# The last layer's quantised context, moved from the opening to the first feed-forward network, in an eight-core transformer kernel

## The diff under test

The key and the value product of L3's cross-attention (and with them the rounding and the masking that follow) get a modelled earliest start of 95 us, which lies in L0's cross-attention and feed-forward network; before, they could start when their weights had landed. No computation is added, removed or altered. The scheduler then makes all engines' orders anew, with a changed table of corrections (about 60 of its entries; most belong to steps of the opening and of L0). So the order of other steps may change too, anywhere in the kernel.

```diff
 LEAD = {('load', 2): -46.5, ('load', 3): -49.0, ...
...
-        ('score', 'L0s', 0): -91.8, ('row_max', 'L0s', 0): -122.8, ('max_hi', 'L0s', 0): -101.7,
-        ('max_mid', 'L0s', 0): -96.7, ('turn_max', 'L0s', 0): 104.5, ('q_max', 'L0s', 0): -18.9,
+        ('score', 'L0s', 0): -91.8, ('row_max', 'L0s', 0): -107.1, ('max_hi', 'L0s', 0): -101.7,
+        ('max_mid', 'L0s', 0): -100.5, ('turn_max', 'L0s', 0): 104.5, ('q_max', 'L0s', 0): -10.2,
...
+QUANT_CONTEXT = 95.0
...
     def context_keys(start):
 
         for a in CROSS:
+            start = QUANT_CONTEXT if a in QUANT else start
             x = add("tensor", "context_k", a, start=start)
             if a in QUANT:
                 x = add("vector", "context_integers", a, after=[x])
```

More of the change, by code:

```diff
@@ L187 @@
 LEAD = {('load', 2): -46.5, ('load', 3): -49.0, ('load', 5): 122.6, ('load', 6): -69.5, ('load', 7): 4.3,
-        ('load', 8): 310.9, ('load', 9): -41.6, ('load', 10): 20.3, ('identity',): 15.5, ('center_vectors',): -240.7,
+        ('load', 8): 310.9, ('load', 9): -41.6, ('load', 10): 20.3, ('identity',): 10.2, ('center_vectors',): -230.7,
         ('vectors_centred',): -48.1, ('weight_mean', 'L1s'): -424.7, ('weight_centred', 'L1s'): -38.6,
[1 row of a table removed]
[1 row of a table added]
         ('weight_centred', 'L1'): -16.3, ('weight_mean', 'L2c'): -550.7, ('weight_centred', 'L2c'): 84.5,
         ('weight_mean', 'L0s'): 170.5, ('weight_centred', 'L0s'): 109.9, ('weight_mean', 'L0c'): -46.9,
[2 rows of a table removed]
[2 rows of a table added]
         ('fold_weight', 'L0c'): 35.6, ('fold_bias', 'L1c'): 21.8, ('fold_weight', 'L1c'): 20.4,
[1 row of a table removed]
[1 row of a table added]
         ('square', 'L0n1', 0): -123.5, ('variance', 'L0n1', 0): -228.7, ('normalise', 'L0n1', 0): -39.9,
[2 rows of a table removed]
[2 rows of a table added]
         ('to_k', 'L0s', 0): 7.7, ('part_hi', 'L0s', 0): 28.0, ('part_rest', 'L0s', 0): 18.3,
@@ L302 @@
         ('integers', 'L3c', 0): -75.1, ('cross_score', 'L3c', 0): -8.6, ('cross_max', 'L3c', 0): 40.8,
[6 rows of a table removed]
-        ('down', 'L3', 0): -0.9, ('ff_add', 'L3', 0): 11.7, ('store', 0, ('x_add', ('L3', 0))): 50.3,
[11 rows of a table removed]
-        ('store', 1, ('x_add', ('L3', 1))): 23.2}
[7 rows of a table added]
+        ('store', 0, ('x_add', ('L3', 0))): 50.3, ('center', 'L3n2', 1): -71.3, ('project_n', 'L3s', 1): -208.2,
[10 rows of a table added]
+        ('ff_add', 'L3', 1): 37.3, ('store', 1, ('x_add', ('L3', 1))): 23.2}
 X_LOADED, WEIGHTS_LOADED, FIRST_LOADS_ISSUED = (4.9, 5.7), (6.0, 14.3), 5.5
```

## The computation

```python
def _fq(x, delta, zp, n_bits):
    xi = _round_ste(x / delta) + zp
    xq = jnp.clip(xi, 0.0, 2.0 ** n_bits - 1.0)
    return (xq - zp) * delta

def _attn(x, ctx, wq, wk, wv, wo, bo, dq, dk, dv, dw):      # L3
    b, n, _ = x.shape
    m = ctx.shape[1]
    q = (x @ wq).reshape(b, n, H, DH).transpose(0, 2, 1, 3)
    k = (ctx @ wk).reshape(b, m, H, DH).transpose(0, 2, 1, 3)
    v = (ctx @ wv).reshape(b, m, H, DH).transpose(0, 2, 1, 3)
    sim = jnp.einsum('bhid,bhjd->bhij', _fq(q, dq, 128.0, 8), _fq(k, dk, 128.0, 8)) * SCALE
    attn = jax.nn.softmax(sim, axis=-1)
    out = jnp.einsum('bhij,bhjd->bhid', _fq(attn, dw, 0.0, 8), _fq(v, dv, 128.0, 8))
    out = out.transpose(0, 2, 1, 3).reshape(b, n, D)
    return out @ wo + bo
...
x = L0(x, ctx); x = L1(ctx, x); x = L2(x, ctx)
h1 = _ln(x, ...); x = _attn(h1, h1, ...) + x               # L3 self
h2 = _ln(x, ...); x = _attn(h2, context, ...) + x          # L3 cross
h3 = _ln(x, ...); hg = h3 @ ff_w1 + ff_b1
a, g = jnp.split(hg, 2, axis=-1)
x = a * jax.nn.gelu(g, approximate=False) @ ff_w2 + ff_b2 + x
```

## Where the time went without the edit

| | us |
|---|---|
| median of three runs | 329.2 |
| the profiled execution | 328.8 |
| its span, first to last instruction, slowest core | 327.0 |
| all cores' spans | 324.7 to 327.0 |
| TensorE busy in the span | 305.6 (93%) |
| VectorE busy | 256.8 (79%) |
| ScalarE busy | 236.2 (72%) |
| GpSimd busy | 69.4 (21%) |
| VectorE share of the chain that ended last | 38% |
| of it the row maxima, L1801 | 18% |

### Profiler output for the unedited kernel

The page is one execution under the profiler, slowest core; times in us unless marked ns, Lnnn a source line. Parts: engine busy times, 40 slices in busy tenths (PEclk is TensorE's granted clock), DMA queues, the critical chain, the costliest instruction groups (busy, mean ns, idle before and its releaser), DMA issues.

```text
span 327.0 us, 7753 instructions; the slowest of 8 cores (324.7 to 327.0 us)
## 1 busy us (share of the span) xinstructions
PE 305.6 (93%) x2736; PEld 199.4 (61%) x2736; DVE 256.8 (79%) x527; ACT 236.2 (72%) x510; POOL 69.4 (21%) x116
## 2 busy tenths in 40 slices
PE   8987999999999999999999999999998899988986
PEld 7864333345766876644344666677677676656776
DVE  2799999998883686999986886483729788998763
ACT  2675688688368778478889647767772588998685
POOL 9193012230000000000000000000000456676240
PEclk9999999999999999999999999999999889999999
DMA  6880000000000000000000000000000000000000
GB/s 130 235 290 2 0 3 2 3 0 2 2 2 2 0 2 0 2 2 3 0 3 2 2 0 2 1 2 0 2 1 2 0 2 1 2 2 1 3 2 16
DMA packets 3252, 5.95 MB, mean 18 GB/s; under 512 B 784, under 2 KB 1936, under 8 KB 3216
## 3 DMA queue, kind: packets, MB, share of 16 engines
q1 hardware_dynamic: 3216, 5.46, 6.0%
HBM read 5.33 MB, written 0.13 MB: 17 GB/s over the span
## 4 chain that ended last, share of the span: by engine, by line
PE 51%; DVE 38%; issue 6%; ACT 4%; POOL 0%; DVEq 0%; POOLq 0%
DVE neg_max L1801 18%; PE banks L1263 7%; PE banks L1382 6%; PE banks L1174 5%; PE banks L1271 5%; PE banks L1250 4%; PE banks L1303 4%; PE banks L1407 3%; PE banks L1366 2%; PE banks L1197 2%; DVE L0s_terms L1815 2%; PE banks L1206 2%; PE banks L1216 2%; DVE neg_max L1898 2%; PE banks L1279 2%
## 5 line engine op out<-in xcount | busy, mean ns | idle before, releaser
L1543 ACT ACTIVATE probs<-banks 128x512 f32<-128x512 f32 x128 | 69.7, 594 | 23.3 <-PE banks L1366 22.3
L1801 DVE TENSOR_REDUCE neg_max<-banks 128x2 f32<-128x1024 f32 x64 | 74.9, 1215 | 2.9 <-PE banks L1330 2.9
L1174 PE MATMUL banks<-mean_weights 128*128 128x128 f32 x314 | 50.8, 297 | 1.9 <-POOL complement L1076 1.2
L1174 PEld LDWEIGHTS banks<-mean_weights 128*128 128x128 f32 x314 | 43.5, 203 | 10.1 <-issue 6.8
L1127 POOL TENSOR_TENSOR hidden<-hidden,out_sums 128x256 f32<-128x256 f32 x10 | 7.3, 728 | 166.4 <-ACT out_sums L1556 166.4
L1382 PE MATMUL banks<-probs,v_ones 128*32 128x256 f32 x512 | 39.4, 390 | 0.0
L1584 ACT ACTIVATE probs<-banks,neg_max_scaled,quant_scalars 128x512 f32<-128x512 f32 x32 | 24.6, 777 | 7.4 <-POOL neg_max_scaled L1142 7.4
L1263 PE MATMUL banks<-identity,cross_scores 128*77 128x128 f32 x144 | 25.3, 279 | 0.2
L1149 POOL TENSOR_SCALAR probs<-probs,prob_reciprocals 128x512 f32<-128x512 f32 x32 | 21.8, 695 | 8.3 <-DVE prob_reciprocals L1906 8.0
L1705 DVE TENSOR_REDUCE neg_max<-banks 128x8 f32<-128x616 f32 x24 | 19.0, 792 | 3.7 <-PE banks L1250 3.6
L1263 PEld LDWEIGHTS banks<-identity,cross_scores 128*77 128x77 f32 x144 | 17.8, 147 | 6.5 <-issue 2.1
(11 more groups left out here) (178 smaller groups left out, 630.4 us busy)
## 6 DMA issues: line engine op xcount, KB each, us to landing
weights<-weights_in SPq DMA_DIRECT2D x3, 512.0 KB, 10.8
weights<-weights_in SPq DMA_DIRECT2D x3, 256.0 KB, 10.2
weights<-weights_in SPq DMA_DIRECT2D x1, 704.0 KB, 8.2
weights<-weights_in SPq DMA_DIRECT2D x1, 448.0 KB, 11.4
weights<-weights_in SPq DMA_DIRECT2D x2, 192.0 KB, 7.3
term_rows<-term_rows_in SPq DMA_DIRECT2D x4, 96.0 KB, 3.9
weights<-weights_in SPq DMA_DIRECT2D x1, 320.0 KB, 11.1
x<-x_t SPq DMA_DIRECT2D x2, 128.0 KB, 2.6
```

The source lines that it names most:

```text
L1174: nc.tensor.matmul(banks[:, place, 0:128], mean_w[:, :], mean_w[:, :], start=True, stop=True)
L1543: nc.scalar.activation(P[:, p.place["probs", (a, s, g, kt)], SEQ * e:SEQ * e + SEQ], bank(("score_t", args)), ACT.Exp, scale=SCALE[a]).the ...
L1801: nc.vector.tensor_reduce(nmax[:, ATTENTIONS.index(a), s, u, h:h + PAIR], banks[:, place:place + PAIR, :], AX.X, ALU.max, negate=True).the ...
```

## Timing with the edit

Faster: a run takes 0.69% less time than it did.

The changed kernel takes 326.08 us, the median of 20 runs (325.84 to 326.53 for most), against 328.85 us for the kernel before, measured beside it in 20 runs. The ratio is 0.9931, with a 95% interval of 0.9919 to 0.9943: by it the change saves 2.3 us (1.9 to 2.7). The difference of the medians is 2.8 us. The prediction counted from 329.2 us, the median of three runs; of the 20 runs here, five of the kernel before took 327.3 to 327.7 us and 14 took 328.6 to 329.3. The profiled execution took 326.5 us, with a span of 324.7 us on its slowest core; the eight spans are 323.4 to 324.7 us.

What follows compares the result with a forecast made beforehand. From 20 to about 75 us VectorE was taken as the limit, with the first self-attention's row maxima back to back. The terms 0.5 + 1.2 - 0.5 gave 1.2 us less, so 328.0 us, range 326.7 to 329.5.

Steps and rivals of the forecast that it cites:

- The collision: Last layer's key mask on GpSimd holds the small VectorE cast of the first maxima; about 0.2 instead of 1.42 us, saving 1.2.
- The earlier first maximum: First self-attention: row maxima start about 0.5 us earlier, without the last layer's roundings on VectorE and two products on TensorE.
- TensorE's half: Ahead of the first scores: two products leave TensorE, about 0.2 to 0.25 us each.
- VectorE's half: Ahead of the first maxima: with the rounding gone they can use 0.25 us at once, as they then wait for scores.
- What is given back in the first feed-forward network: TensorE, the limit there, takes the two products, 0.4 to 0.5 us; rounding and mask should fit into idle time.
- The new orders may add or take half a microsecond: Elsewhere in the kernel: no change of the work seen, but reordering may shift the time by half a microsecond either way.
- the sum for one core: Whole kernel: 0.5 + 1.2 - 0.5 = 1.2 us less, so 328.0 us.
- The way to a slower time: Mask or context multiplications on GpSimd meet small VectorE operations TensorE waits for, plus bank waits: about 330.2 us; slower 0.15.

## Looking back

### Why the time fell by 2.3 to 2.8 us where 1.2 was predicted

The main cause is the place of GpSimd's mask. In the kernel before it ran from 24.87 to 27.12 us, across a cast of 128x8 elements on VectorE that began at 25.74 us, in the stretch in which VectorE's row maxima set the pace; the cast took 1.42 us and now takes 0.19. With nothing but the mask moved to 91 us, and VectorE's, TensorE's and ScalarE's orders untouched, the cast took 0.18 us, the stretch of the maxima shortened by 1.23 us on all eight cores, and the kernel took 327.1 us beside 328.9.

- **The collision, read as a cast that is held until the mask ends, 1.2 us predicted: right.** It measured 1.23 us. The Trainium skill ("SBUF — State Buffer", Who interferes with whom) states that copies, casts and `tensor_scalar` can take a pair of SBUF ports that VectorE shares with GpSimd, that a `tensor_reduce` cannot on this chip, and that the one that issues first has the pair for its whole length while the other waits. Beside the mask the traces agree: the cast from SBUF took 1.42 against 0.19 us and a `tensor_scalar` of 77x128 from SBUF 1.77 against 0.26 us, each ending within 0.1 us of the mask's end, while the row maxima from PSUM (4.60 and 4.62 us for four) and a `tensor_scalar` from PSUM (0.35 against 0.34 us) are not held. They don't agree beside every GpSimd operation: those 0.26 us were measured while a `tensor_scalar` of 128x128 ran on GpSimd (20.36 us, 0.18 us after its start), so there nothing was held, and no run here shows what makes the difference.
- **The earlier first maximum, 0.5 us predicted: right in kind, too small.** It measured 0.82 us. TensorE's half was right: on core 0 the two products took 0.41 us off the way to the scores (the second spread begins 3.87 us after the first, then 3.46). VectorE's half was 0.42 us where the prediction had 0.25. The row of the scores shows four matmuls, 0.61 us together, and the prediction took its end for the moment at which the first maximum could start; but one maximum reads 1024 columns, the product of two of these matmuls. After the change, when nothing else holds VectorE, the first maximum starts 0.43 us after the scores' start, and that is what the rounding was in the way of.
- **What is given back in the first feed-forward network, 0.4 to 0.5 us predicted: right.** It measured 0.39 us, on every core. With the mask alone moved it was nil, so the mask costs nothing there. With products, roundings and mask moved under the old table it was 0.40 us, the size of two products on a TensorE that is busy 9.98 of 10 us. That the roundings cost nothing there, though one step was held for 1.5 us, is likely by this size and not shown by a run of its own.
- **"The new orders may add or take half a microsecond": they hardly did.** The new table without the new start gave 328.8 us beside 328.9, with 0.12 us less in the maxima and 0.18 us more ahead of them.
- **The step that failed: the sum for one core was taken for the sum of the slowest.** The prediction added three terms to 1.2 us less and took the result for the time. The measured 326.1 us lies below its range, which began at 326.7. Its terms measured -0.82 - 1.34 + 0.39 = -1.8 us on each core; these alone would give 327.1 us, inside the range. The time is that of the slowest core, whose mean clock of 0.995 stood in the profile, and the prediction gave no term to what it cost. Near 260 us some cores run 3.4 us at half clock and lose 1.1 us, in both kernels. In 26 of 31 runs of the kernel before the slowest core was one whose clock had fallen, with a median of 328.9 us; in the five runs in which none fell it was 327.6 us. In the changed kernel such a fall costs next to nothing: 326.2 us with such a core as the slowest (13 runs) and 326.1 without (6 runs). With two idle stretches of TensorE ahead of that place filled with matmuls that nobody reads, the changed kernel took 325.9 us, and the kernel before 327.7 us in the three of its six runs in which no clock fell. Between runs without a fall, then, the change is worth 1.7 to 1.8 us, the direct terms; the last 0.5 to 1 us of the measured gain is a loss at half clock that mostly no longer lands on the slowest core.
- **What of this loss is not placed.** Of the 26 runs, 15 have a slowest core with a mean clock of 0.995, the value that goes with a fall near 260 us in the profiles, and a median of 328.8 us: that fall alone makes the 1.2 us over 327.6. The other 11 have a core at 0.989 or 0.990, and so have, with the idle stretches filled, the other three of the six runs, at 329.4 us. No profile holds a core of this kind, so its fall is not placed.
- **The way to a slower time** was a mask that meets other small VectorE operations on the path. It does meet one, at 97.55 us, where VectorE is busy 7.66 of 10 us, and the 0.39 us above is all that was lost there.

What stays open is why the fall near 260 us lands on late cores in the kernel before and on early ones in the changed one. It isn't only so in the two profiles: over all runs the cores with a mean clock of 0.995 have a mean span 1.7 us longer than the unbroken ones in the kernel before and 0.5 us longer in the changed one, where the fall itself costs 1.1 us. One explanation was that the time of arrival decides, so that all cores 1.2 us later or earlier would move the fall from one group to the other and the time by about 1 us more than the shift. Another was chance, with the shift and no more. With 1.14 us of VectorE work put back the changed kernel took 1.85 us more, between the 1.2 us of chance and the 2.3 us of arrival, and with the mask alone moved the time, 327.1 us, was also between the two (327.6 and 326.3). Both runs say that a shift changes the share of cores hit (45 of 88 with the work put back, 39 of 152 without), and neither gives the rule.

### What to carry to other kernels

Look in the timeline for a small VectorE operation that takes several times its usual length, and see whether a GpSimd operation ends where it ends, as not every GpSimd operation beside it holds it; then move the GpSimd operation to a stretch in which VectorE isn't the limit. That can be worth more than the VectorE work that moves with it (1.23 against 0.42 us here). When a time is that of the slowest of eight cores, read the spans and clocks of all cores first, and give a gain that starts from a core whose clock fell a term of its own. Before a wait is read from a merged row, count how many of its instructions the waiting operation needs.

### What the runs showed of the hardware that was not expected

- A cast of 16 bytes per partition (128x8 to bf16) waited 1.2 us for a 2.25 us GpSimd multiplication that had started 0.87 us ahead of it.
- Idle stretches of 0.87 and 0.95 us on TensorE, with full ones around them, go with a mean clock of 0.995 on 10 to 51% of the core spans, by kernel; with both filled by matmuls that nobody reads it was on 1 of 48 and 1 of 40. In the profiles of the unfilled kernels every core at 0.995 has its half clock near 260 us.
- The 3.4 us at half clock cost 1.1 us, although TensorE is busy 1.9 to 2.0 of every 2 us there. Of this busy time 0.63 us is filler (L1174 at 262.51 us on core 2 of the kernel before); why the rest costs so little is not shown.
- The same 3.4 us at half clock in the opening was caught once, from 17.9 to 21.3 us in the kernel with the mask alone moved. The way from the first spread to the first maximum took 8.84 us on that core and 6.54 to 7.38 us on the others.
